# A second PSUM bank for the middle chunk of transposed h in a two-layer graph network

## The chip, the cores and the metric

The kernel runs on one core of a Trainium2 chip. The metric is the device time of one execution in microseconds; the time before is the median of 3 runs. Its engines are TensorE (PE), VectorE (DVE), ScalarE (ACT), GpSimd (POOL) and SyncE (SP), which each work through a queue of their own and wait for each other on semaphores.

## The reference

64 samples with 128 nodes of 384 features go through two layers of graph attention, a residual and a final norm. For each layer:

```python
m_left  = einsum('bsh,oh->bso', h, W_left[l])       # "n" in the kernel, side 0
m_right = einsum('bsh,oh->bso', h, W_right[l])      # side 1
u_left  = einsum('bih,bjh->bij', h, m_left)  / sqrt(H)
u_right = einsum('bih,bjh->bij', h, m_right) / sqrt(H)
u = u_left * (upper triangle of adj, with diagonal) + u_right * (its strict transpose)
e = exp(u) * adj
attention = e / (sum(e) + 1e-10)
h_lin = einsum('bsh,oh->bso', h, W_lin[l]) + b_lin[l]     # the "values"
h = relu(layer_norm(matmul(attention, h_lin)))            # "context", normalised
```

and after both layers `layernorm(x + h)`. All is float32.

## The kernel before

**Tiles.** Four samples form a group (G = 4), 16 groups in all. One group in one layer is a *unit* k, 32 units. Each unit runs in step k of every engine, and its tail (exponential, context, norm) in step k + 1. From k = 1 to 30 the layers alternate: odd k is layer 0 of a new group, even k is layer 1 of an older one. So in an even step (2 to 28) the h that is transposed for unit k + 1 comes straight from the input `x_in`, and in an odd step (3 to 29) it is the normalised result `c_sb` of the first layer. Even steps from 4 on also hold the residual and the final norm of a group that has left the second layer (`residual`, `final_scalars`, `final_apply`); k = 2 has none yet.

Each float32 operand is split in a high and a low part, and a product is three matmuls (`product3`, lines 282 to 284). The features lie in three chunks of 128 (KC = 3).

**A step of TensorE**, written out by hand (lines 416 to 457). `values(q)` multiplies sample q's h with W_lin into bank `ps_v[q % 2]`, `projection(o)` makes one chunk and side of n for all four samples in bank `ps_n[o % 2]`, `context(q)` applies the attention of unit k - 1 (bank `ps_c`), and `scores` makes u (banks `ps_u`). `transposes(c)` turns chunk c of the next unit's h for all four samples, four transposes of 128 x 128, which fill one bank. In the steps that the change touches the order is: values 0, 1, 2; projection 0; context 0; (odd steps: the transposes of adj;) projection 1; context 1; transposes 0; projection 2; context 2; transposes 1; projection 3; context 3; transposes 2; projections 4, 5; values 3; scores. The steps k = 0, 1 and 30 are called `late`: they make the transposes after the projections, with banks of their own (`t_bank`).

**Who reads a chunk.** All three chunks go through the one bank `ps_t`. In an even step ScalarE copies it to the high part `hT_hi` (`h_next`, line 527), and VectorE then subtracts that from the bank to get the low part `hT_lo` (`h_split`, line 781), so the bank is free when VectorE is done (semaphore `dve_tlo`). In an odd step ScalarE alone reads it, into `h_full` with the layer's ReLU (line 533, semaphore `act_h`), and VectorE works on from SBUF. The next chunk's transposes wait for the reader of the one before:

```python
                        elif from_x:
                            need(pe, dve_tlo, 3 * (k + 1) + c)
                        else:
                            need(pe, act_h, 3 * g + c)
```

**What VectorE has ahead of `h_split(0)`** in an even step from 4 on: `n_low(0)` (the low part of projection 0, line 687), `stats(0)`, `residual(2)`, `n_low(1)`, `stats(1)`, `residual(3)`, `final_scalars`; and behind it `n_low(2)`, `stats(2)`, `h_split(1)`, `n_low(3)`. `n_low(o)` waits for ScalarE's `n_high(o)` (line 510), and `projection(o)` waits for `n_low(o - 2)`, which frees its bank. `v_bias(q)` (line 681) reads `ps_v[q % 2]`, adds the bias into `vb` and counts `dve_vb`; `v_bias(1)` stands early in a step, `v_bias(3)` is its last work.

Of the kernel before, what the change touches and what calls it, by code (L numbers as in the profile page):

```python
# [14 lines left out]
def gnn_resnorm_kernel(nc, x, adj, w_left, w_right, w_lin, b_lin, ln_a, ln_b, out):  # L15
# [29 lines left out]
    with ExitStack() as ctx:  # L45
# [3 lines left out]
        def sem(name):  # L49
            return ctx.enter_context(nc.semaphore(name))  # L50
# [48 lines left out]
        def bank(name):  # L99
            return ctx.enter_context(nc.psum_tensor(name, [P, 512], F32))  # L100

        ps_v = [bank(f"ps_v{i}") for i in range(2)]
# [3 lines left out]
        ps_t = bank("ps_t")  # L106

        t_bank = [ps_t, ps_c, ps_v[1]]
        wlin_bank = [ps_u + [ps_n[0]], [ps_c] + ps_v]

        def c_bank(q, k):
# [27 lines left out]
        act_h = sem("act_h")  # L139
# [12 lines left out]
        dve_tlo = sem("dve_tlo")  # L152
        dve_vb = sem("dve_vb")
# [23 lines left out]
        def need(eng, s, n):  # L177
            if n > 0:
                eng.wait_ge(s, n)
# [3 lines left out]
        def layer_of(k):  # L183
            return 0 if k == 0 or (k % 2 and k < NU - 1) else 1

        def group_of(k):
            if k == NU - 1:
                return NG - 1
            return (k + 1) // 2 if layer_of(k) == 0 else k // 2 - 1

        def unit_of(g, layer):
            if layer == 0:
                return max(0, 2 * g - 1)
            return NU - 1 if g == NG - 1 else 2 * g + 2
# [5 lines left out]
        def late(k):  # L200

            return k < 2 or k == NU - 2

        def high_parts(k):

            return sum(1 if layer_of(n) else 3 for n in range(k))
# [72 lines left out]
        def _(pe):  # L279
            def product3(dst, parts, first, last):  # L280
                s_hi, s_lo, m_hi, m_lo = parts
                nc.tensor.matmul(dst, s_hi, m_hi, start=first, stop=False)  # L282
                nc.tensor.matmul(dst, s_hi, m_lo, start=False, stop=False)  # L283
                return nc.tensor.matmul(dst, s_lo, m_hi, start=False, stop=last)  # L284
# [11 lines left out]
            def step(k):  # L296
# [4 lines left out]
                def values(q):  # L301
                    need(pe, dve_vb, 4 * k + q - 1)
                    for c in range(KC):
                        if q == 0:
                            need(pe, dve_tlo, 3 * k + c + 1)
                        last = product3(ps_v[q % 2][:, 0:H],
                                        (hT_hi[hb][:, c, q, :], hT_lo[hb][:, c, q, :],
                                         wlin_hi[layer][:, c, :], wlin_lo[layer][:, c, :]),
                                        c == 0, c == KC - 1)
                    last.then_inc(pe_v, 1)  # L310

                def projection(o):
                    ch, side = divmod(o, 2)
                    if k == 0 and o < 2:
                        pe.wait_ge(dve_wlo, 4 + side)
                    need(pe, dve_nlo, 6 * k + o - 1)
                    for c in range(KC):
                        last = product3(ps_n[o % 2][:, :],
                                        (w_hi[layer][side][:, c, ch * P:(ch + 1) * P],
                                         w_lo[layer][side][:, c, ch * P:(ch + 1) * P],  # L320
                                         hT_hi[hb][:, c, :, :], hT_lo[hb][:, c, :, :]),
                                        c == 0, c == KC - 1)
                    last.then_inc(pe_n, 1)
# [13 lines left out]
                def context(q):  # L337
# [4 lines left out]
                    product3(c_bank(q, k)[:, 0:HV], (e_hi[:, q, :], e_lo[:, q, :], v_hi[pb][:, q, :],  # L342
                                                     v_lo[pb][:, q, :]), True, True).then_inc(pe_c, 1)

                def transposes(c):

                    g = group_of(k + 1)
                    from_x = layer_of(k + 1) == 0
                    src = x_in[g % 2] if from_x else c_sb[unit_of(g, 0) % 2]
                    if c == 0 and from_x:  # L350
                        need(pe, d_x[g % 2], 16 * (g // 2 + 1))
                    if late(k) or k < 0:
                        dst = t_bank[c]
                        if c == 0:
                            need(pe, act_at, (k + 1) // 2)
                        if c == 1:
                            need(pe, act_c, 4 * k)
                            if k == 0:
                                pe.wait_ge(dve_wlo, 8)
                        if c == 2:  # L360
                            need(pe, dve_vb, 4 * (k + 1))
                    else:
                        dst = ps_t
                        if c == 0:
                            need(pe, act_at, (k + 1) // 2 + (k % 2))
                        elif from_x:
                            need(pe, dve_tlo, 3 * (k + 1) + c)
                        else:
                            need(pe, act_h, 3 * g + c)
                    for q in range(G):  # L370
                        if c == 0 and not from_x:
                            if q < 2:
                                need(pe, dve_norm, 2 * g + q + 1)
                            else:
                                need(pe, act_norm, 2 * unit_of(g, 0) + q - 1)
                        last = nc.tensor.transpose(dst[:, q * P:(q + 1) * P],  # L376
                                                   src[:, q, c * P:(c + 1) * P], ident[:, :])
                    last.then_inc(pe_t, 1)
# [11 lines left out]
                if k == -1:  # L390
                    for c in range(KC):
                        transposes(c)
                    wlin_transposes(0, c_sb[0])
                    return
# [34 lines left out]
                if not late(k):  # L429
                    transposes(0)  # L430
# [3 lines left out]
                if not late(k):  # L434
                    transposes(1)
# [5 lines left out]
                projection(4)  # L441
                projection(5)
                if not late(k):
                    values(3)
                if k == 0:
                    wlin_transposes(1, x_res)
# [15 lines left out]
            for k in range(-1, NU + 1):  # L462
                step(k)

        @block.scalar
        def _(act):
# [13 lines left out]
            def step(k):  # L480
# [40 lines left out]
                def h_next(c):  # L521


                    src = t_bank[c] if late(k) or k < 0 else ps_t
                    need(act, pe_t, 3 * (k + 1) + c + 1)
                    if layer_of(k + 1) == 0:
                        nc.scalar.activation(hT_hi[pb][:, c, :, :],
                                             src[:, :].rearrange("p (q i) -> p q i", q=G), ACT.Copy)\
                            .then_inc(act_thi, 1)
                        return  # L530
                    if k == 1 and c == 0:
                        act.wait_ge(d_small, 16 * 4)
                    nc.scalar.activation(h_full[:, c, :], src[:, :], ACT.Relu,
                                         bias=b0_col[:, c:c + 1], scale=a0_col[:, c:c + 1])\
                        .then_inc(act_h, 1)
# [17 lines left out]
                if k == -1:  # L553
                    for c in range(KC):
                        h_next(c)
                    wlin_hi_parts(0)
                    return
# [46 lines left out]
                if not late(k):  # L604
                    h_next(0)
# [3 lines left out]
                if not late(k):  # L609
                    h_next(1)  # L610
# [32 lines left out]
        def _(dve):  # L643
# [12 lines left out]
            def step(k):  # L656
# [109 lines left out]
                def h_split(c):  # L766
                    g = group_of(k + 1)
                    hi = hT_hi[pb][:, c, :, :]
                    if layer_of(k + 1) == 0:
                        src = t_bank[c] if late(k) or k < 0 else ps_t  # L770
                        src = src[:, :].rearrange("p (q i) -> p q i", q=G)
                        need(dve, act_thi, high_parts(k + 1) + c + 1)
                    else:
                        src = h_full[:, c, :].rearrange("p (q i) -> p q i", q=G)
                        if c < 2:
                            need(dve, act_h, 3 * g + c + 1)
                            nc.vector.tensor_copy(hi, src).then_inc(dve_thi, 1)
                            need(dve, dve_thi, 2 * g + c + 1)
                        else:
                            need(dve, act_thi, high_parts(k + 1) + 1)  # L780
                    nc.vector.tensor_tensor(hT_lo[pb][:, c, :, :], src, hi.bitcast(F32),  # L781
                                            ALU.subtract).then_inc(dve_tlo, 1)
# [80 lines left out]
                if not late(k):  # L863
                    h_split(0)
# [197 lines left out]
```

## Time and profile before

| | |
|---|---|
| median of 3 runs | 905.05 us (904.9 to 905.12) |
| the profiled execution | 905.63 us |
| its span in the profile | 903.8 us |
| TensorE busy | 865.6 us (96%) |
| VectorE busy | 611.3 us (68%) |
| ScalarE busy | 406.9 us (45%) |
| GpSimd busy | 377.7 us (42%) |
| mean granted clock of TensorE | 0.986 of 2.4 GHz |

The span runs from the first to the last instruction of the profiled execution, whose own time is a little longer. Matmuls follow each other in a pipeline: the next starts before the one ahead has ended, so distances between starts say how long a stretch took, and the duration of a single matmul doesn't. Weight loads lie beside the matmuls and are a row of their own.

### The profile page before, as it was taken

The page shows a single profiled execution, that of the slowest core. Times are in us where ns is not written, and L with a number is a line of the kernel's source. Part 1 is how long each engine was busy: PE and PEld are TensorE (multiplying, and loading weights), DVE is VectorE, ACT ScalarE, POOL GpSimd, SP SyncE. Part 2 cuts the span into 40 slices and gives each one's busy share as a digit, 9 for nine tenths or more (in the row PEclk, how much of TensorE's full clock was granted, in tenths as well). Part 3 has the DMA queues.
Part 4 walks back from the last instruction along what each step waited for, and adds up shares of the span by engine and source line. Part 5 has one row for each costly group of instructions (what it writes and reads, how often), then busy time and mean ns, then how long its engine had stood idle before and what let it go on. Part 6 is the DMA issues. An engine that isn't in the chain of part 4 may idle for free.

```text
span 903.8 us, 13622 instructions
## 1 busy us (share of the span) xinstructions
PE 865.6 (96%) x4898; PEld 782.3 (87%) x4898; DVE 611.3 (68%) x1344; ACT 406.9 (45%) x780; POOL 377.7 (42%) x409
## 2 busy tenths in 40 slices
PE   8999999999999999999999999999999999999980
PEld 7898989988899898989988899898889988899880
DVE  3546585776757668585776757668585776757767
ACT  3444444445444454544445444444444445444440
POOL 1223454423545244454423545343454423545234
PEclk9999999999999999999999999999999999999995
DMA  9201002030120302112030110302112020110001
GB/s 317 85 1 47 13 21 85 12 106 12 40 78 1 105 13 71 47 31 75 13 106 12 50 69 1 106 12 70 48 35 72 13 71 1 35 37 1 36 0 70
DMA packets 36449, 45.56 MB, mean 50 GB/s; under 512 B 1952, under 2 KB 36256, under 8 KB 36384
## 3 DMA queue, kind: packets, MB, share of 16 engines
q1 hardware_dynamic: 36384, 44.70, 15.1%
q8 instruction: 39, 0.64, 0.3%
q14 instruction: 26, 0.21, 0.1%
HBM read 32.12 MB, written 12.58 MB: 49 GB/s over the span
## 4 chain that ended last, share of the span: by engine, by line
PE 86%; DVE 8%; POOL 2%; ACT 2%; issue 1%; DMA 0%; POOLq 0%; DVEq 0%; ACTq 0%
PE ps_n L284 14%; PE ps_n L282 13%; PE ps_n L283 13%; PE ps_v L282 7%; PE ps_v L284 7%; PE ps_v L283 7%; PE ps_u L284 5%; PE ps_u L282 5%; PE ps_u L283 5%; PE ps_t L376 4%; PE ps_c L284 2%; PE ps_c L282 2%; PE ps_c L283 2%; DVE c_sb L745 1%; DVE hT_lo L781 1%
## 5 line engine op out<-in xcount | busy, mean ns | idle before, releaser
L687 DVE TENSOR_TENSOR n_lo<-ps_n,n_hi 128x512 fp32r<-128x512 f32 x192 | 132.5, 690 | 146.8 <-ACT n_hi L510 146.4
L510 ACT ACTIVATE n_hi<-ps_n 128x512 fp32r<-128x512 f32 x192 | 114.3, 595 | 215.9 <-PE ps_n L284 215.9
L942 POOL TENSOR_TENSOR v_lo<-vb,v_hi 128x384 fp32r<-128x384 f32 x128 | 132.7, 1037 | 186.3 <-ACT v_hi L498 170.2
L282 PE MATMUL ps_v<-wlinT_hi,hT_hi 128*128 128x384 f32 x384 | 129.8, 338 | 3.6 <-DVE wlinT_lo L646 1.9
L284 PE MATMUL ps_v<-wlinT_hi,hT_lo 128*128 128x384 f32 x384 | 129.5, 337 | 0.0
L283 PE MATMUL ps_v<-wlinT_lo,hT_hi 128*128 128x384 f32 x384 | 129.2, 336 | 0.0
L282 PE MATMUL ps_n<-hT_hi,wL_hi 128*128 128x512 f32 x288 | 117.6, 408 | 0.0
L282 PE MATMUL ps_n<-hT_hi,wR_hi 128*128 128x512 f32 x288 | 116.4, 404 | 0.0
L284 PE MATMUL ps_n<-hT_hi,wL_lo 128*128 128x512 f32 x288 | 113.9, 395 | 0.0
L953 POOL TENSOR_TENSOR std<-mv,half 128x4 f32<-128x4 f32 x32 | 32.4, 1012 | 194.3 <-DVE mv L702 194.3
L284 PE MATMUL ps_n<-hT_hi,wR_lo 128*128 128x512 f32 x288 | 113.0, 392 | 0.0
L283 PE MATMUL ps_n<-hT_lo,wL_hi 128*128 128x512 f32 x288 | 112.9, 392 | 0.0
L283 PE MATMUL ps_n<-hT_lo,wR_hi 128*128 128x512 f32 x288 | 112.3, 390 | 0.0
L282 PE MATMUL ps_u<-n_hi,hT_hi 128*128 128x256 f32 x384 | 108.9, 284 | 0.0
L284 PE MATMUL ps_u<-n_hi,hT_lo 128*128 128x256 f32 x384 | 108.6, 283 | 0.0
L283 PE MATMUL ps_u<-n_lo,hT_hi 128*128 128x256 f32 x384 | 108.5, 283 | 0.0
L681 DVE TENSOR_TENSOR vb<-ps_v,b_bc 128x384 f32<-128x384 f32 x128 | 70.7, 553 | 54.4 <-PE ps_v L284 50.8
L498 ACT ACTIVATE v_hi<-vb 128x384 fp32r<-128x384 f32 x128 | 66.7, 522 | 79.9 <-DVE vb L681 78.2
L668 DVE TENSOR_TENSOR um<-ps_u,mask 128x512 f32<-128x512 f32 x64 | 43.9, 686 | 61.5 <-PE ps_u L284 55.8
L282 PEld LDWEIGHTS ps_v<-wlinT_hi,hT_hi 128*128 128x128 f32 x384 | 72.8, 190 | 5.6 <-DVE vb L681 2.3
L283 PEld LDWEIGHTS ps_v<-wlinT_lo,hT_hi 128*128 128x128 f32 x384 | 72.8, 190 | 1.1
L282 PEld LDWEIGHTS ps_u<-n_hi,hT_hi 128*128 128x128 f32 x384 | 73.3, 191 | 0.2
(113 smaller groups left out, 1764.6 us busy)
## 6 DMA issues: line engine op xcount, KB each, us to landing
x_in<-in_x_dram SPq DMA_DIRECT2D x16, 768.0 KB, 4.4
out_dram<-y_out SPq DMA_DIRECT2D x15, 768.0 KB, 3.6
x_res<-in_x_dram SPq DMA_DIRECT2D x14, 768.0 KB, 4.3
adj_in<-in_adj_dram SPq DMA_DIRECT2D x16, 256.0 KB, 2.8
c_sb<-in_L_gnn_W_left_dram SPq DMA_DIRECT2D x2, 576.0 KB, 6.1
y_out<-in_L_gnn_W_right_dram SPq DMA_DIRECT2D x2, 576.0 KB, 6.6
out_dram<-y_out SPq DMA_DIRECT2D x2, 384.0 KB, 2.6
c_sb<-in_L_gnn_W_lin_dram SPq DMA_DIRECT2D x1, 576.0 KB, 5.5
```

Of the source, the lines that this page charges most:

```text
L282: nc.tensor.matmul(dst, s_hi, m_hi, start=first, stop=False)
L283: nc.tensor.matmul(dst, s_hi, m_lo, start=False, stop=False)
L284: return nc.tensor.matmul(dst, s_lo, m_hi, start=False, stop=last)
L376: last = nc.tensor.transpose(dst[:, q * P:(q + 1) * P], src[:, q, c * P:(c + 1) * P], ident[:, :])
L498: nc.scalar.activation(v_hi[n % 2][:, q, 0:H], vb[:, q % 2, :], ACT.Copy)\
L510: nc.scalar.activation(n_hi[:, ch, :, side, :], ps_n[o % 2][:, :].rearrange("p (q i) -> p q i", q=G), ACT.Copy).then_inc(act_nhi, 1)
L668: nc.vector.tensor_tensor(um[:, p].rearrange("p q s i -> p (q s i)"), ps_u[p][:, :], mask[g % 2][:, 2 * p:2 * p + 2].rearrange("p q s i -> ...
L681: nc.vector.tensor_tensor(vb[:, q % 2, :], ps_v[q % 2][:, 0:H], b_bc[:, layer_of(n), :], ALU.add).then_inc(dve_vb, 1)
L687: nc.vector.tensor_tensor(n_lo[:, ch, :, side, :], ps_n[o % 2][:, :].rearrange("p (q i) -> p q i", q=G), n_hi[:, ch, :, side, :].bitcast(F32),
L745: nc.vector.scalar_tensor_tensor(z, z, 0.0, x_of[:, q, :], ALU.max, ALU.add)\
L942: nc.gpsimd.tensor_tensor(v_lo[n % 2][:, q, 0:H], vb[:, q % 2, :], v_hi[n % 2][:, q, 0:H].bitcast(F32), ALU.subtract)\
L953: nc.gpsimd.tensor_tensor(std[:, :], mv[:, :, 1], half[:, :], ALU.pow)\
```

## The change

In the steps that aren't late the second chunk of transposed h goes into `ps_v[1]`, the bank in which the values of samples 1 and 3 are made, and the first and the third chunk stay in `ps_t`. The second chunk's transposes wait for `v_bias(1)`, the third's for the reader of the first, and `values(3)`, which writes `ps_v[1]` again, for the reader of the second. Readers take the bank from the same table. The late steps stay as they are. No instruction is added or left out on any engine, and every queue keeps its order.

```diff
+        mid_bank = [ps_t, ps_v[1], ps_t]
...
+                def mid_bank_read(chunks):
+
+                    if layer_of(k + 1) == 0:
+                        need(pe, dve_tlo, 3 * (k + 1) + chunks)
+                    else:
+                        need(pe, act_h, 3 * group_of(k + 1) + chunks)
+
                 def transposes(c):
...
                     else:
-                        dst = ps_t
+                        dst = mid_bank[c]
                         if c == 0:
                             need(pe, act_at, (k + 1) // 2 + (k % 2))
-                        elif from_x:
-                            need(pe, dve_tlo, 3 * (k + 1) + c)
+                        elif c == 1:
+                            need(pe, dve_vb, 4 * k + 2)
                         else:
-                            need(pe, act_h, 3 * g + c)
+                            mid_bank_read(1)
...
                 if not late(k):
+                    mid_bank_read(2)
                     values(3)
...
-                    src = t_bank[c] if late(k) or k < 0 else ps_t
+                    src = t_bank[c] if late(k) or k < 0 else mid_bank[c]
```

The last pair of lines stands twice, in `h_next` of ScalarE and in `h_split` of VectorE.

TensorE's queue in an even step, from the end of `context(2)` over `transposes(1)` and `projection(3)` to `transposes(2)`, with the semaphores that an instruction waits for. Before:

```order
L282 MATMUL ps_c<-v_hi,e_hi 128x386 [waits act_vhi,act_c,pool_vlo,pool_elo]
...
L376 MATMUL ps_t<-ident,x_in 128x128 [waits dve_tlo]
L376 MATMUL ps_t<-ident,x_in 128x128 x3
L282 MATMUL ps_n<-hT_hi,wR_hi 128x512 [waits dve_nlo]
...
L376 MATMUL ps_t<-ident,x_in 128x128 [waits dve_tlo]
L376 MATMUL ps_t<-ident,x_in 128x128 x3
```

The same place of the change (its lines are numbered 8 higher here, 1 higher in `product3`):

```order
L283 MATMUL ps_c<-v_hi,e_hi 128x386 [waits act_vhi,act_c,pool_vlo,pool_elo]
...
L384 MATMUL ps_v<-ident,x_in 128x128 [waits dve_vb]
L384 MATMUL ps_v<-ident,x_in 128x128 x3
L283 MATMUL ps_n<-hT_hi,wR_hi 128x512 [waits dve_nlo]
...
L384 MATMUL ps_t<-ident,x_in 128x128 [waits dve_tlo]
L384 MATMUL ps_t<-ident,x_in 128x128 x3
```

The second chunk's transposes stand where they stood, but write `ps_v` and wait for `dve_vb` in place of `dve_tlo`; the third's wait for `dve_tlo` as before, for a count lower by one.

TensorE's queue at the end of the same step, from the last matmuls of `projection(5)` over `values(3)` to the scores. Before:

```order
L284 MATMUL ps_n<-hT_hi,wR_lo 128x512
L282 MATMUL ps_v<-wlinT_hi,hT_hi 128x384 [waits dve_vb]
L283 MATMUL ps_v<-wlinT_lo,hT_hi 128x384
L284 MATMUL ps_v<-wlinT_hi,hT_lo 128x384
...
L282 MATMUL ps_u<-n_hi,hT_hi 128x256 [waits dve_um,dve_nlo]
```

And in the change:

```order
L285 MATMUL ps_n<-hT_hi,wR_lo 128x512
L283 MATMUL ps_v<-wlinT_hi,hT_hi 128x384 [waits dve_vb,dve_tlo]
L284 MATMUL ps_v<-wlinT_lo,hT_hi 128x384
L285 MATMUL ps_v<-wlinT_hi,hT_lo 128x384
...
L283 MATMUL ps_u<-n_hi,hT_hi 128x256 [waits dve_um,dve_nlo]
```

The first matmul of `values(3)` waits for one semaphore more, `dve_tlo`; nothing has moved.

## Rows read from the trace of the kernel before

**Rows 1.** The page: its first lines, and the chain that ended last by engine.

```profile
span 903.8 us, 13622 instructions
...
PE 865.6 (96%) x4898; PEld 782.3 (87%) x4898; DVE 611.3 (68%) x1344; ACT 406.9 (45%) x780; POOL 377.7 (42%) x409
...
PE 86%; DVE 8%; POOL 2%; ACT 2%; issue 1%; DMA 0%; POOLq 0%; DVEq 0%; ACTq 0%
```

**Rows 2.** Waits of TensorE: us in total, times, longest us.

```profile
PE ps_t L376 <- DVE hT_lo L781: 7.2, 13, 0.6
```

**Rows 3.** Timeline of TensorE, first and last of 13: start, us, [idle <-releaser].

```profile
134.39 0.66 PE L376 MATMUL ps_t<-ident,x_in 128*128 128x128 f32 x4 [0.55 <-DVE hT_lo L781]
...
783.99 0.66 PE L376 MATMUL ps_t<-ident,x_in 128*128 128x128 f32 x4 [0.55 <-DVE hT_lo L781]
```

**Rows 4.** Chain that ended last, 238 to 244 us (k = 8).

```profile
238.55 0.61 ACT n_hi L510
...
239.18 0.69 DVE n_lo L687
...
242.01 0.60 DVE hT_lo L781
```

**Rows 5.** Timeline of TensorE, step k = 8.

```profile
239.25 0.48 PE L282 MATMUL ps_n<-hT_hi,wL_hi 128*128 128x512 f32 x1
...
241.18 0.40 PE L284 MATMUL ps_n<-hT_hi,wL_lo 128*128 128x512 f32 x1
241.41 0.34 PE L282 MATMUL ps_c<-v_hi,e_hi 128*128 128x386 f32 x1
...
241.76 0.34 PE L284 MATMUL ps_c<-v_hi,e_lo 128*128 128x386 f32 x1
242.66 0.65 PE L376 MATMUL ps_t<-ident,x_in 128*128 128x128 f32 x4 [0.55 <-DVE hT_lo L781]
243.07 0.48 PE L282 MATMUL ps_n<-hT_hi,wR_hi 128*128 128x512 f32 x1
...
246.12 0.48 PE L282 MATMUL ps_n<-hT_hi,wL_hi 128*128 128x512 f32 x1
```

**Rows 6.** Timeline of TensorE, step k = 2.

```profile
77.63 0.48 PE L282 MATMUL ps_n<-hT_hi,wL_hi 128*128 128x512 f32 x1
...
80.68 0.47 PE L282 MATMUL ps_n<-hT_hi,wR_hi 128*128 128x512 f32 x1
```

**Rows 7.** Timeline of VectorE, step k = 8.

```profile
232.66 0.55 DVE L681 TENSOR_TENSOR vb<-ps_v,b_bc 128x384 f32<-128x384 f32 x1
...
242.52 0.68 DVE L687 TENSOR_TENSOR n_lo<-ps_n,n_hi 128x512 fp32r<-128x512 f32 x1
243.12 0.55 DVE L694 BATCH_NORM_STATS2 bn<-c_sb 128x6 f32<-128x384 f32 x1
243.98 0.69 DVE L781 TENSOR_TENSOR hT_lo<-ps_t,hT_hi 128x512 fp32r<-128x512 f32 x1 [0.31 <-ACT hT_hi L527]
...
251.37 0.69 DVE L687 TENSOR_TENSOR n_lo<-ps_n,n_hi 128x512 fp32r<-128x512 f32 x1
```

**Rows 8.** Timeline of ScalarE, step k = 8.

```profile
243.35 0.60 ACT L527 ACTIVATE hT_hi<-ps_t 128x512 fp32r<-128x512 f32 x1 [0.72 <-PE ps_t L376]
```

**Rows 9.** Timeline of TensorE, end of step k = 8.

```profile
250.33 0.33 PE L282 MATMUL ps_v<-wlinT_hi,hT_hi 128*128 128x384 f32 x1
...
253.34 0.28 PE L282 MATMUL ps_u<-n_hi,hT_hi 128*128 128x256 f32 x1
```

**Rows 10.** Timelines of ScalarE and TensorE, step k = 7.

```profile
216.12 0.78 ACT L533 ACTIVATE h_full<-ps_t,b_col,a_col 128x512 f32<-128x512 f32 x1
...
223.10 0.33 PE L282 MATMUL ps_v<-wlinT_hi,hT_hi 128*128 128x384 f32 x1
```

**Rows 11.** Windows: busy us (count) of PE, PEld, DVE, ACT, POOL; then PEclk.

```profile
208.00:262.00 54.00, 53.45 (x305) 48.35 (x304) 37.62 (x83) 24.84 (x49) 23.33 (x26) 1.00 0.16 49
804.00:858.00 54.00, 54.00 (x304) 48.57 (x303) 38.39 (x85) 26.20 (x50) 23.71 (x26) 1.00 0.04 16
```

More of the change, by code:

```diff
@@ L769, in h_split @@
                     if layer_of(k + 1) == 0:
-                        src = t_bank[c] if late(k) or k < 0 else ps_t
+                        src = t_bank[c] if late(k) or k < 0 else mid_bank[c]
                         src = src[:, :].rearrange("p (q i) -> p q i", q=G)
```

## The prediction

> **What bounds the kernel now.** The page comes first: TensorE is busy in 865.6 of 903.8 us (96%), and the chain that ended last runs through TensorE for 86% of the span and through VectorE for 8% [rows 1]. So a microsecond counts only if TensorE gets it back, and VectorE has some places at which it holds TensorE up. Next the waits of TensorE: one entry stands above all others, the transposes of line 376 waiting for the `hT_lo` subtraction of line 781, 13 times, 7.2 us together [rows 2]. The timeline of TensorE shows the first of them at 134.39 us and the last at 783.99 us [rows 3]. That is one in every second step from k = 4 to k = 28, 13 steps, with (783.99 - 134.39) / 12 = 54.13 us from one to the next, and each shows 0.55 to 0.56 us of idle time. k = 2, the 14th step of this kind, has none.
>
> The chain of waits says what is late [rows 4]. `n_high(1)` on ScalarE (238.55) releases `n_low(1)` on VectorE (239.18), and behind it VectorE works without a break: statistics, the residual of the fourth sample, the scalars of the final norm, and only then `h_split(0)` (242.01 to 242.61). That is the subtraction that reads chunk 0 out of `ps_t`, and chunk 1 may not be written there before it is over, so `transposes(1)` starts at 242.66 [rows 5]. k = 2 has no final norm to do, and so no wait.
>
> **What the wait costs.** The idle entry says 0.55 us, but the starts on TensorE say more. From the first matmul of `projection(2)` to the first of `projection(3)` are 243.07 - 239.25 = 3.82 us where the wait is, and 246.12 - 243.07 = 3.05 us for the next, alike piece without one [rows 5]. In k = 2, with the same instructions and no wait, it is 80.68 - 77.63 = 3.05 us [rows 6]. So the wait costs 0.77 us of TensorE's time. The idle entry is shorter because it counts from the modelled end of the last matmul (241.76 + 0.34 = 242.10), while in a stream the next one would have started 0.18 us after its start (the pace from 241.41 to 241.76, two starts), at 241.94: that is 0.72 us of the 0.77, and the other 0.05 us go in the block of transposes.
>
> The two readings give 13 x 0.55 = 7.2 us and 13 x 0.77 = 10.0 us. I take the second, since the distance between starts is what the step loses. The Trainium skill, "TensorE: Matmul & The Clock Gate", section "Single matmul latency", puts the constant of an isolated matmul at about 166 ns beyond its columns when the clock is full, which a stream hides. By it a wait would cost 0.55 + 0.17 = 0.72 us, an estimate from that page, and the 13 waits 9.4 us; the trace agrees with its direction and has 0.77.
>
> **The change part by part.** *Removed*: `transposes(1)` no longer waits for the reading of chunk 0. *Added in its place*: it waits for `v_bias(1)`, the read of `ps_v[1]` of the second sample. VectorE did that at 232.66, 0.55 us long, over 8.7 us before the 241.94 at which the transposes would now start [rows 7]. This wait costs nothing; were its cover gone, it would cost what the old one does.
>
> *Moved*: the reading of chunk 0 is now asked for by `transposes(2)`. It is over at 242.61 [rows 4]; `transposes(2)` comes just ahead of the `projection(4)` that started at 246.12, which will be 245.35, and the transposes 0.4 us ahead of that (243.07 - 242.66), 245.0 [rows 5]. So 2.4 us of slack remain, and the stall isn't handed on.
>
> *Added*: `values(3)` waits for the reading of chunk 1. Before, the second `hT_hi` copy started at 243.35 and `h_split(1)` at 243.98, 0.69 us long [rows 7, 8]. With the transposes 0.7 us earlier the copy is over early, and `h_split(1)` starts when VectorE is free of the statistics at 243.12 + 0.55 = 243.67, so it ends at about 244.4. `values(3)` started at 250.33 [rows 9] and will want to at 249.56: 5.2 us of slack. In the steps with h of the first layer, ScalarE alone reads the chunk (216.12, 0.78 us) and `values(3)` starts at 223.10, 6.2 us after [rows 10]. The queue of TensorE behind `values(3)` is the scores, the end of the step; nothing waits, so they don't either. One more semaphore on the first matmul of `values(3)` is costed at nothing: the first matmul of each `context` has four, and it starts 241.41 - 241.18 = 0.23 us after the one ahead of it, which is the projection's own pace [rows 5]. Bounds of this: below, 0, as one wait more can't gain; above, 28 times the 0.05 us that the released block of transposes lost beside its idle time, 1.4 us. I take 0, the pace of the row with four waits.
>
> **What is late next.** VectorE does the same work as before, so the work behind the old wait must still come in time. `n_low(2)` started at 242.52, straight behind `h_split(0)` [rows 7]; it is needed by `projection(4)` at 245.35 and is over by 243.21, with 2.1 us to spare. From there VectorE waited for ScalarE and TensorE again, so it moves up with them. The tightest place I find is `n_low(5)`: 251.37 + 0.69 = 252.06, against `scores(0, (2,))` at 253.34 [rows 7, 9], 1.3 us. Its whole queue begins with an `n_low(4)` that TensorE sets, so it should move up by the same 0.77 us. Even if it stayed, 0.5 us would remain.
>
> The clock doesn't matter here. A stretch of 54 us with the wait in it was granted 1.00, and so was the last full one, where TensorE's row shows 54.00 busy us of 54 [rows 11]. The start, the end and the late steps k = 0, 1 and 30 are not touched.
>
> **The sum.** 13 x 0.77 = 10.0 us off the profiled span of 903.8 gives 893.8 us. The profiled execution took 905.63 us, 1.8 us more than its span, and the median of the runs is 905.05, 0.6 us under it. With the same 1.2 us between span and median the time is **895.0 us**, 1.1% less.
>
> **The rivals.**
> *Only the idle time comes back.* 7.2 us, so 897.9 us. For it: it is what the wait entry says. Against it: k = 2 and the piece after the wait both run 3.05 us [rows 5, 6].
> *The wait moves, and nothing is gained.* The VectorE queue between `n_low(1)` and `h_split(0)` might truly set the pace of the step; TensorE would then stop 0.77 us at `projection(4)` or at `scores(0, (2,))` instead: 905.0 us. It decides from 2.1 us (or 0.5 to 1.3 us) more delay on VectorE. For it: VectorE works without a break for 3.4 us ahead of the wait [rows 4]. Against it: those slacks, and VectorE is idle again before the second `hT_hi` is ready. The same page of the Trainium skill, in "HAM oscillation", tells of a matmul kernel to which double-buffering PSUM "gave no further gain"; there the waits were for transfers, here the wait entry names the reader of the bank.
> *`values(3)` waits, and it gets slower.* In 28 steps the fourth sample's values now hang on the readers of chunk 1. With w us of wait in each, the time is 895.0 + 28 w, above 905.05 + 0.2% from w = 0.42, which needs `h_split(1)` and its like 5.6 us later than I have them; w = 0.6 would give 911.8 us. For it: `h_split(1)` stands in the very queue of VectorE that is late today. Against it: 5.2 and 6.2 us of slack.
>
> **How the numbers follow.** Forecast (all of the 0.77 us back) 0.85; only the idle time, or 1 to 3 us lost on new small waits, 0.08; the wait moves, 0.04; slower by `values(3)` 0.03. The range takes the first two: its lower end 0.8 us under the forecast, since some of the 13 waits may have cost 0.8 us rather than 0.77, and since runs differ by 0.2 us; its upper end at the idle-only case of 897.9 with 0.3 us on it. About 0.2% (1.8 us) is what a measurement of this kernel tells from no change. Faster is the sum of the first two cases, 0.93; same 0.04; slower 0.03.
>
> **What would show it.** Right: the wait of line 376's transposes for `hT_lo` gone from TensorE's waits (13 entries fewer), projection-to-projection 3.05 us in every step, the same stage coming each 53.36 us instead of 54.13, `hT_hi` of chunk 1 starting about 0.7 us after `c_copy(2)` began, and no wait at `values(3)`. Wrong: a new entry of `ps_v` or `ps_n` waiting for `hT_lo`, `h_full` or `n_lo`; a granted clock under 1.00 in the middle stages; or a period that shrank by only 0.55 us.

## The result and the profile after

The change takes 895.59 us (median; 895.18 to 896.3) against 905.09 us for the kernel before: the ratio is 0.9896, with a 95% interval of 0.9879 to 0.9913, so it is 1.0% faster. (905.05 us, from which the forecast was worked out, is the median of three of these runs of the kernel before, 905.09 that of four.) The forecast was 895.0 us within 894.2 to 898.2.

The first lines of the page after and the chain that ended last by engine, beside [rows 1]:

```profile
span 893.5 us, 13650 instructions
...
PE 862.3 (97%) x4898; PEld 782.4 (88%) x4898; DVE 610.2 (68%) x1344; ACT 406.3 (45%) x780; POOL 377.7 (42%) x409
...
PE 94%; DVE 3%; POOL 1%; issue 1%; ACT 1%; POOLq 0%; DVEq 0%
```

The span is 10.3 us shorter than before. TensorE's share of the chain that ended last rose from 86% to 94%, VectorE's fell from 8% to 3%. TensorE's waits, beside [rows 2] (us in total, times, longest):

```profile
PE ps_v L283 <- DVE wlinT_lo L655: 2.0, 1, 2.0
PE ps_v L283 <- DVE vb L690: 1.7, 2, 0.8
...
PE ps_t L394 <- DVE hT_lo L790: 0.6, 1, 0.6
...
PE ps_n L283 <- DVE n_lo L696: 0.4, 1, 0.4
```

The entry of [rows 2], 13 waits of 7.2 us together, is gone. What is left stands once or twice in the run, at its start and end. The last of these rows is new, 0.4 us in step 0; the part on why the prediction was right comes back to it.

The page after also counts 28 instructions more than [rows 1], 13650 and 13622. They are semaphore waits in TensorE's queue, one in each of the 28 steps in which `values(3)` has its second wait, so "No instruction is added or left out on any engine" isn't true of the queue, though it is of the work: TensorE has 4898 matmuls and as many weight loads in both.

TensorE in step k = 8 after the change, the piece of [rows 5] and the end of [rows 9] (start us, us, engine, line, operation). Line 384 is the transposes' and line 283 the first matmul's of a product:

```profile
237.50 0.48 PE L283 MATMUL ps_n<-hT_hi,wL_hi 128*128 128x512 f32 x1
...
240.01 0.34 PE L285 MATMUL ps_c<-v_hi,e_lo 128*128 128x386 f32 x1
240.19 0.60 PE L384 MATMUL ps_v<-ident,x_in 128*128 128x128 f32 x4
240.55 0.47 PE L283 MATMUL ps_n<-hT_hi,wR_hi 128*128 128x512 f32 x1
...
243.23 0.60 PE L384 MATMUL ps_t<-ident,x_in 128*128 128x128 f32 x4
243.59 0.48 PE L283 MATMUL ps_n<-hT_hi,wL_hi 128*128 128x512 f32 x1
...
247.80 0.33 PE L283 MATMUL ps_v<-wlinT_hi,hT_hi 128*128 128x384 f32 x1
...
250.81 0.28 PE L283 MATMUL ps_u<-n_hi,hT_hi 128*128 128x256 f32 x1
```

`transposes(1)` starts 0.18 us after the last matmul of `context(2)`, and the two pieces are 240.55 - 237.50 = 3.05 and 243.59 - 240.55 = 3.04 us, where the first was 3.82. `values(3)` starts at 247.80, 0.23 us after the matmul ahead of it (247.57), the projection's own pace, so its added wait cost nothing. VectorE in the same step, beside [rows 7]:

```profile
230.91 0.54 DVE L690 TENSOR_TENSOR vb<-ps_v,b_bc 128x384 f32<-128x384 f32 x1
...
240.17 0.69 DVE L790 TENSOR_TENSOR hT_lo<-ps_t,hT_hi 128x512 fp32r<-128x512 f32 x1
240.77 0.68 DVE L696 TENSOR_TENSOR n_lo<-ps_n,n_hi 128x512 fp32r<-128x512 f32 x1
241.37 0.55 DVE L703 BATCH_NORM_STATS2 bn<-c_sb 128x6 f32<-128x384 f32 x1
241.83 0.67 DVE L790 TENSOR_TENSOR hT_lo<-ps_v,hT_hi 128x512 fp32r<-128x512 f32 x1
243.53 0.69 DVE L696 TENSOR_TENSOR n_lo<-ps_n,n_hi 128x512 fp32r<-128x512 f32 x1 [1.03 <-ACT n_hi L519]
...
248.84 0.68 DVE L696 TENSOR_TENSOR n_lo<-ps_n,n_hi 128x512 fp32r<-128x512 f32 x1
```

It works in the old order at the old pace: `h_split(0)` now starts 0.02 us before the transposes of the next chunk (240.17 and 240.19), and they no longer care. `h_split(1)`, now reading `ps_v`, ends at 241.83 + 0.67 = 242.50, and `values(3)` starts 5.3 us later. ScalarE, beside [rows 8], has the second copy without idle time ahead of it:

```profile
240.39 0.49 ACT L512 ACTIVATE c_sb<-ps_c 128x386 f32<-128x386 f32 x1
240.83 0.60 ACT L536 ACTIVATE hT_hi<-ps_v 128x512 fp32r<-128x512 f32 x1
```

The second chunk's transposes in the first and the last of the 13 steps, beside [rows 3]:

```profile
133.49 0.60 PE L384 MATMUL ps_v<-ident,x_in 128*128 128x128 f32 x4
...
773.73 0.60 PE L384 MATMUL ps_v<-ident,x_in 128*128 128x128 f32 x4
```

(773.73 - 133.49) / 12 = 53.35 us from one to the next, against 54.13 before: each wait was worth 0.78 us, and 13 of them 10.1 us. Laid side by side matmul by matmul from the adj transposes of step 0 on, the two traces part by 10.04 us at the second chunk's transposes, 0.77 us each, and by 0.1 us in the matmuls of the projections, which start up to 0.01 us closer in places. TensorE's row has no hole any more, and the clock stayed where it was, beside [rows 11] (windows: length, busy us of PE, PEld, DVE, ACT, POOL, then the granted clock):

```profile
206.00:259.00 53.00, 53.00 (x304) 48.24 (x303) 37.40 (x83) 24.91 (x48) 23.14 (x25) 1.00 0.16 50
```

### The profile page after: what moved, and what is told of

Read it like the earlier page. It is cut to its first block, busy times and chain, and to the rows that moved or that the text cites. A ratio compares the mean times of both kernels' runs of the same rounds, so it can differ in the third digit from the quotient of the medians.

```text
span 893.5 us, 13650 instructions
## 1 busy us (share of the span) xinstructions
PE 862.3 (97%) x4898; PEld 782.4 (88%) x4898; DVE 610.2 (68%) x1344; ACT 406.3 (45%) x780; POOL 377.7 (42%) x409
## 4 chain that ended last, share of the span: by engine, by line
PE 94%; DVE 3%; POOL 1%; issue 1%; ACT 1%; POOLq 0%; DVEq 0%
PE ps_n L285 15%; PE ps_n L283 15%; PE ps_n L284 15%; PE ps_v L283 7%; PE ps_v L285 7%; PE ps_v L284 7%; PE ps_u L285 5%; PE ps_u L283 5%; PE ps_u L284 5%; PE ps_t L384 3%; PE ps_c L285 2%; PE ps_c L283 2%; PE ps_c L284 2%; PE ps_v L384 1%; PE ps_t L394 1%
## 5 line engine op out<-in xcount | busy, mean ns | idle before, releaser
L284 PEld LDWEIGHTS ps_u<-n_lo,hT_hi 128*128 128x128 f32 x384 | 73.4, 191 | 0.1
```

## The experiments

Each kernel ran beside the kernel before on the same chip. The device time of a run also holds its start, whose length differs from run to run: the transposes of adj in step 0, all of whose work is alike in these kernels, start between 36.5 and 38.9 us. They belong to step 0, which no edit touches. So for each profiled execution the table also gives the *rest*, which is the span (known to 0.1 us) less the start of those transposes. It repeats to 0.1 us among the kernels without the 13 waits, and to 0.3 us among the three that have them as before. The ratio of each kernel is to runs of the kernel before in its own series, whose median was between 905.09 and 906.19 us.

| kernel | median us | ratio to before (95%) | start | rest | rest less that of before |
|---|---|---|---|---|---|
| before | 905.09 | 1 | 36.76 | 867.04 | |
| the change | 895.59 | 0.9896 (0.9879 to 0.9913) | 36.57 | 856.93 | -10.11 |
| second bank in even steps only | 895.96 | 0.9898 (0.9883 to 0.9913) | 38.20 | 856.90 | -10.14 |
| second bank in odd steps only | 905.77 | 1.0004 (0.9995 to 1.0013) | 36.98 | 867.02 | -0.02 |
| one bank, `h_split(0)` earlier | 896.18 | 0.9900 (0.9884 to 0.9917) | 36.60 | 856.90 | -10.14 |
| third chunk in `ps_v[1]` | 905.75 | 1.0001 (0.9991 to 1.0010) | 36.47 | 866.73 | -0.31 |
| chunks 0 and 2 in `ps_v[1]` | 896.06 | 0.9886 (0.9872 to 0.9901) | 37.42 | 856.88 | -10.16 |
| the change + 2 statistics | 896.92 | 0.9901 (0.9886 to 0.9916) | 37.44 | 856.86 | -10.18 |
| the change + 6 statistics | 905.08 | 0.9987 (0.9977 to 0.9996) | 37.74 | 865.56 | -1.48 |
| before + 2 statistics | 917.97 | 1.0132 (1.0115 to 1.0149) | 36.86 | 878.54 | +11.50 |
| the change again | 896.42 | 0.9898 (0.9883 to 0.9913) | 37.45 | 856.85 | -10.19 |
| the change + `h_split(0)` earlier | 896.42 | 0.9893 (0.9878 to 0.9908) | 37.58 | 856.92 | -10.12 |
| the change + `v_bias(0)` first | 894.88 | 0.9874 (0.9858 to 0.9891) | 38.90 | 854.90 | -12.14 |

### One half of the steps alone

```diff
-        mid_bank = [ps_t, ps_v[1], ps_t]
+        def mid_bank(k, c):
+            return ps_v[1] if c == 1 and k % 2 == 0 else ps_t
...
-                        elif c == 1:
-                            need(pe, dve_vb, 4 * k + 2)
-                        else:
-                            mid_bank_read(1)
+                        elif k % 2 == 0:
+                            if c == 1:
+                                need(pe, dve_vb, 4 * k + 2)
+                            else:
+                                mid_bank_read(1)
+                        else:
+                            mid_bank_read(c)
...
-                    mid_bank_read(2)
+                    if k % 2 == 0:
+                        mid_bank_read(2)
                     values(3)
```

Readers take the bank from `mid_bank(k, c)` too. That is the kernel for the even steps; the one for the odd steps has `k % 2` in place of `k % 2 == 0`.

> The second bank is used only in the even steps (h from x, where the 13 waits stood); odd steps keep all three chunks in ps_t, as before. Theory (all of the gain is the 13 waits for h_split(0), 0.77 to 0.78 us each): 895.6 us, ratio to before 0.989 to 0.990, like the full change, and no wait of the transposes. Rival (some of the gain comes from the odd steps, where chunk 1 no longer waits for h_full): between 896.5 and 905.

> The second bank is used only in the odd steps (normalised first layer); even steps keep all three chunks in ps_t. Theory: 905.1 us, ratio 1.000 within 0.1%, and the 13 waits of the transposes for hT_lo, 7.2 us together, are all still there. Rival (values(3) pays for its new wait in the odd steps): above 906; rival (odd steps gained): under 904.

The even steps alone give all of it: a rest of 856.90 us, and 0.9898. The odd steps alone give nothing: 867.02 us, and 1.0004. Their waits of TensorE:

```profile
PE ps_t L388 <- DVE hT_lo L795: 7.2, 13, 0.6
```

The 13 waits are there in full. And `values(3)`, which in each kernel waits for the new reader in its own half of the steps, costs nothing in either.

### The same gain without a second bank

```diff
+                if not late(k):
+                    h_split(0)
                 if final is not None:
                     residual(3, final)
                     final_scalars(final)
-                if not late(k):
-                    h_split(0)
```

> The kernel before with its one bank; on VectorE alone h_split(0) is moved ahead of residual(3) and final_scalars. Theory (the bank is only kept by VectorE's queue: residual, statistics and scalars, 242.01 - 240.34 = 1.67 us, stand between the statistics and the subtraction): h_split(0) starts at about 240.3 and ends at about 240.95 in step 8, before the 241.94 at which the transposes want the bank, so the time is that of the change, 895.6 us (ratio 0.989 to 0.990), without a second bank. Rival (the transposes wait for the bank for some other cause than that queue, or what is moved behind is then late, at rstd or n_low(2)): 898 to 905.

The rest is 856.90 us, that of the change within 0.1 us, with all three chunks in `ps_t`. TensorE's `transposes(1)` and VectorE in step k = 8 of this kernel:

```profile
240.22 0.60 PE L376 MATMUL ps_t<-ident,x_in 128*128 128x128 f32 x4
```

```profile
238.07 0.55 DVE L694 BATCH_NORM_STATS2 bn<-c_sb 128x6 f32<-128x384 f32 x1
238.53 0.67 DVE L781 TENSOR_TENSOR hT_lo<-ps_t,hT_hi 128x512 fp32r<-128x512 f32 x1
239.12 0.55 DVE L745 SCALAR_TENSOR_TENSOR c_sb<-c_sb,x_res 128x384 f32<-128x384 f32 x1
239.71 0.56 DVE L748 BATCH_NORM_STATS2 fbn<-c_sb 128x6 f32<-128x384 f32 x1
240.30 0.38 DVE L753 BATCH_NORM_AGGREGATE fmv<-fbn 128x2 f32<-128x6 f32 x4
240.72 0.17 DVE L755 TENSOR_SCALAR fvar<-fmv 128x4 f32<-128x4 f32 x1
240.79 0.68 DVE L687 TENSOR_TENSOR n_lo<-ps_n,n_hi 128x512 fp32r<-128x512 f32 x1
```

The subtraction (line 781) is over at 239.20, 1.0 us before `transposes(1)` writes the bank again (240.22, without idle time), and the residual, its statistics and the scalars that stood ahead of it now stand behind. `n_low(2)` starts at 240.79, as in the change (240.77). So the bank was not what was short; it was only held by a subtraction queued behind 1.67 us of work for another group.

### Which chunk needs the other bank

The third chunk in `ps_v[1]` in place of the second:

```diff
-        mid_bank = [ps_t, ps_v[1], ps_t]
+        mid_bank = [ps_t, ps_t, ps_v[1]]
...
-                    mid_bank_read(2)
+                    mid_bank_read(3)
                     values(3)
```

(`transposes(1)` waits for the reader of chunk 0 again, `transposes(2)` for `v_bias(1)`.)

> The third chunk goes into ps_v[1] in place of the second, and values(3) waits for the third's reader. Theory (it is chunk 1 that waits for chunk 0's reader; the third's transposes had 2.4 us of slack): the 13 waits stay and the time is 905.1 us, ratio 1.000 within 0.1%; values(3) has some 2 us of slack to the third chunk's reader and doesn't wait. Rival (a second bank relieves the whole row of chunks, whichever uses it): 895.6 to 900. Rival (values(3) now waits): above 906.

```profile
PE ps_t L384 <- DVE hT_lo L790: 7.3, 13, 0.6
```

As expected the 13 waits stay, and the ratio is 1.0001. The rest is 0.3 us shorter than before. The trace shows where: not at the transposes, which are as late as before, but in the matmuls of the projections, which in some steps start up to 0.01 us closer to each other, 0.4 us in the whole run. Why they do isn't shown; it is far below what the runs' times can tell.

The other way round, chunks 0 and 2 in `ps_v[1]` and chunk 1 alone in `ps_t`:

```diff
-        mid_bank = [ps_t, ps_v[1], ps_t]
+        mid_bank = [ps_v[1], ps_t, ps_v[1]]
...
-                    mid_bank_read(2)
+                    mid_bank_read(3)
                     values(3)
```

(The waits move with the banks: `transposes(0)` waits for `v_bias(1)`, `transposes(1)` for the earlier readers of `ps_t`, `transposes(2)` for the reader of chunk 0 as in the change.)

> Chunks 0 and 2 go into ps_v[1] and chunk 1 alone into ps_t; values(3) waits for the reader of chunk 2, the last of the three. Theory: chunk 1 is again in another bank than chunk 0, so the 13 waits are gone; the third chunk's low part ends at 245.09 + 0.66 = 245.75 and values(3) wants to start at about 247.8, which leaves 2.0 us. So 895.6 us, ratio 0.989 to 0.991, like the change. Rival (values(3) waits for the reader, which is behind the aggregate in VectorE's queue): slower than the change by 28 times the wait, 897 to 911.

The waits are gone and the rest is 856.88 us; the ratio, 0.9886, lies just under the 0.989 that was expected. TensorE's `values(3)` and the third chunk's low part on VectorE in step k = 8:

```profile
248.64 0.33 PE L283 MATMUL ps_v<-wlinT_hi,hT_hi 128*128 128x384 f32 x1
```

```profile
245.94 0.66 DVE L791 TENSOR_TENSOR hT_lo<-ps_v,hT_hi 128x512 fp32r<-128x512 f32 x1
```

The read ends at 246.60, 2.0 us ahead of `values(3)`. Of the banks, what matters is only that chunk 1 has another than chunk 0, and even the latest reader leaves `values(3)` alone.

### How much slack the change leaves, and how little there was

Both take more statistics of 128x384, which nothing reads, ahead of `h_split(0)` on VectorE in the 13 steps with a final norm (2 or 6 of them, on the change or on the kernel before):

```diff
                     final_scalars(final)
+                    for i in range(2 if not late(k) else 0):
+                        nc.vector.bn_stats(spare[:, i, :], c_sb[unit_of(final, 1) % 2][:, 3, 0:H])
                 if not late(k):
                     h_split(0)
```

> The kernel before, with the same two statistics ahead of h_split(0). Theory (the wait of chunk 1 is the end of VectorE's queue and is exposed in full): the 13 waits grow from 0.55 to about 1.5 us, and the time by 13 x 0.96 = 12.5 us to 917.6, ratio 1.014. Rival (part of the 0.55 us is something fixed, as a semaphore's latency, and the queue is late by less): 906 to 914.

> The change, with two more statistics of 128x384 on VectorE (into a spare tile, nothing reads them) ahead of h_split(0) in the 13 steps that hold a final norm. They take about 2 x 0.48 = 0.96 us each time. Theory (after the change this stretch of VectorE has 2.1 us of slack to projection(4), and VectorE is idle for 1.03 us ahead of n_low(3)): no change, 895.6 us, ratio to the kernel before 0.989 to 0.991, no wait for n_lo or hT_lo. Rival (VectorE's queue sets the pace and the wait has only moved): up to 13 x 0.96 = 12.5 us more, 908.

> The change, with six more statistics at the same place, about 2.8 to 2.9 us each time. Theory (the slack ends at 2.1 us for n_low(2) against projection(4), and at 2.4 us for h_split(0) against transposes(2)): small waits at both come up, together with the refill of the stream about 0.8 us in each of 13 steps, 10.6 us, so 906 us (range 902 to 912), ratio 1.000. Rival (more slack than I have worked out, as the step can shift): under 900. Rival (no slack at all): 895.6 + 13 x 2.8 = 932.

The kernel before pays for all of it at the transposes. Its waits grew from 7.2 us to 19.2, by 0.92 us each:

```profile
PE ps_t L377 <- DVE hT_lo L782: 19.2, 13, 1.5
```

The two statistics delay `h_split(0)` by 0.93 us (241.01 to 241.94 in the row below), 0.03 us less than expected. The rest grew by 11.5 us and not by 12: laid side by side with the kernel before, 11.97 us are lost at the transposes, and some 0.5 us come back in the matmuls of the projections, which again start up to 0.01 us closer in places.

The change takes the same two statistics for nothing: the rest is 856.86 us. VectorE there:

```profile
241.01 1.01 DVE L874 BATCH_NORM_STATS2 spare<-c_sb 128x6 f32<-128x384 f32 x2
241.94 0.67 DVE L791 TENSOR_TENSOR hT_lo<-ps_t,hT_hi 128x512 fp32r<-128x512 f32 x1
242.53 0.68 DVE L697 TENSOR_TENSOR n_lo<-ps_n,n_hi 128x512 fp32r<-128x512 f32 x1
243.13 0.55 DVE L704 BATCH_NORM_STATS2 bn<-c_sb 128x6 f32<-128x384 f32 x1
243.60 0.67 DVE L791 TENSOR_TENSOR hT_lo<-ps_v,hT_hi 128x512 fp32r<-128x512 f32 x1
244.38 0.69 DVE L697 TENSOR_TENSOR n_lo<-ps_n,n_hi 128x512 fp32r<-128x512 f32 x1
```

The block ahead of `n_low(3)` (244.38), which waited for ScalarE with 1.03 us of idle time in the change, is now nearly full, and what stands behind it makes no wait. With six statistics the slack is used up. TensorE and VectorE in step k = 8:

```profile
243.02 0.47 PE L284 MATMUL ps_n<-hT_hi,wR_hi 128*128 128x512 f32 x1
...
245.53 0.34 PE L286 MATMUL ps_c<-v_hi,e_lo 128*128 128x386 f32 x1
246.14 0.66 PE L385 MATMUL ps_t<-ident,x_in 128*128 128x128 f32 x4 [0.27 <-DVE hT_lo L791]
246.74 0.50 PE L284 MATMUL ps_n<-hT_hi,wL_hi 128*128 128x512 f32 x1
```

```profile
246.74 0.19 PEld L284 LDWEIGHTS ps_n<-hT_hi,wL_hi 128*128 128x128 f32 x1 [0.18 <-DVE n_lo L697]
```

```profile
242.65 2.85 DVE L874 BATCH_NORM_STATS2 spare<-c_sb 128x6 f32<-128x384 f32 x6
245.41 0.67 DVE L791 TENSOR_TENSOR hT_lo<-ps_t,hT_hi 128x512 fp32r<-128x512 f32 x1
246.00 0.68 DVE L697 TENSOR_TENSOR n_lo<-ps_n,n_hi 128x512 fp32r<-128x512 f32 x1
```

From 243.02 to 246.74 are 3.72 us in place of 3.05: 0.67 us lost, 13 times 8.7 us, and the rest is 8.6 us above the change. That is less than the 10.6 us I expected. `n_low(2)` ends at 246.00 + 0.68 = 246.68 and `projection(4)` starts at 246.74. It was due at 243.02 + 3.05 = 246.07, so it lost about what it came late by (`n_low(2)` is 0.61 us behind that), and the refill of the stream that I had put into my 0.8 us was not lost on top. The likely reason is that the transposes ahead of it kept TensorE's stream going; no run separates this. TensorE's waits of this run say 0.27 us, 13 times, at `transposes(2)`, and none is entered for the matmul of `projection(4)`; its wait for `n_lo`, 0.18 us, stands at the weight load ahead of it (the `PEld` row above):

```profile
PE ps_t L385 <- DVE hT_lo L791: 3.5, 13, 0.3
```

So 3.5 us in the table of waits stand beside 8.6 us of time. The slack of 2.1 us at `projection(4)` was sized right: 2.76 us of delay (245.41 - 242.65) less 2.1 are 0.66.

### Both remedies, and one more queue of the same kind

The second bank and the earlier `h_split(0)` together, beside the change once more:

> The change itself once more, so that the two kernels below have it beside them on the same chip: 895.6 us, ratio to the kernel before 0.9896 within 0.1%.

> The second bank and the earlier h_split(0) together. Theory (both remedies take away the same 13 waits): nothing more than either alone, within 0.1% of the change, ratio 0.989 to 0.990. Rival (each also frees something of its own): under 894.

With both the rest is 856.92 us, and that of the change once more 856.85: the two remedies take away the same waits. The forecast ratio of the repeat, 0.9896 within 0.1%, was met with 0.9898.

The trace after the change shows two more waits of TensorE behind a queue of VectorE, 0.83 us each, in steps 1 and 2 (the `vb` row above, at 42.23 and 70.18 us). `v_bias(0)`, which frees a bank for `values(2)`, stands behind `masked(0)`, which waits for GpSimd's masks:

```diff
+                if k in (1, 2):
+                    v_bias(0)
                 if before:
                     masked(0)
-                v_bias(0)
+                if k not in (1, 2):
+                    v_bias(0)
```

> The change, and in steps 1 and 2 VectorE's v_bias(0) stands ahead of masked(0). The trace after the change shows two waits of TensorE in those steps, 0.83 us each, for v_bias(0), which stands in VectorE's queue behind masked(0), and that waits for GpSimd's masks (2.79 us idle until 68.4 us in step 2). The same kind of queue as the one behind the 13 waits. Theory: both waits go, with about 0.2 us of refill each, 2.0 us off the change, ratio to the change 0.9977. Rival (the exponential, now 0.5 us later, holds up context(0), or the waits come up elsewhere): no gain.

VectorE in step 2 of this kernel:

```profile
69.15 0.56 DVE L690 TENSOR_TENSOR vb<-ps_v,b_bc 128x384 f32<-128x384 f32 x1 [2.11 <-PE ps_v L285]
69.83 0.69 DVE L677 TENSOR_TENSOR um<-ps_u,mask 128x512 f32<-128x512 f32 x1
```

`v_bias(0)` (line 690) starts as soon as the values are there, both waits are gone from TensorE's rows, and the rest is 854.90 us, 2.0 us under the change: 1.0 us for each entry of 0.83 us. The median is 1.5 us under that of the change in the same series (894.88 and 896.42), and each of its four runs is shorter than each of the change's four, but the two ratios' intervals overlap. The 2.0 us are shown by the trace; the times alone only point the same way. The start of its profiled execution was the longest of all (38.90 us); a stretch of it ran at the lower of TensorE's two clock levels (1.2 of 2.4 GHz), right behind a wait of 1.76 us for `n_lo` (a window with the columns as above):

```profile
23.00:26.00 3.00, 3.00 (x8) 2.34 (x7) 0.71 (x2) 1.01 (x2) 0.87 (x1) 0.50 0.02 9
```

## Why the prediction was right

**The wait and its cause.** Right: the 13 waits are gone, the even steps give all the gain, and moving `h_split(0)` alone gives it as well.

**Its price.** I had the choice between the idle time (0.55 us, 7.2 us in all) and the distance of starts (0.77 us, 10.0 us). The distance was right, with 0.77 us at each transpose block, 0.78 us in the period and 10.1 us in the rest. The first rival, 897.9 us, is out. The estimate of 0.72 us from the Trainium skill's constant in "Single matmul latency" ("TensorE: Matmul & The Clock Gate") agrees with what the start of the first transpose lost (242.66 - 241.94); the 0.05 us that the block of transposes lost behind it isn't in that constant, and the measured 0.77 us decides.

**The sum.** 895.0 us against 895.59, 0.6 us off. The span of the profiled execution was forecast as 893.8 us and was 893.5, of which 0.2 us came from a shorter start (36.57 in place of 36.76). The term that was off is the 1.2 us from the profiled span to the median of the runs, which came out as 2.1: before, the median lay 0.6 us under the profiled run, and here it lies 0.4 us above its 895.18. The start, which differs by more than that from run to run, is the likely reason, but the unprofiled runs don't show it.

**The added waits.** Right, with each added semaphore wait an instruction that cost no time: `v_bias(1)` is over at 230.91 + 0.54, 8.7 us early; `values(3)` has 5.3 us of slack where 5.2 was worked out; even with chunk 2's reader it has 2.0.

**What is late next.** Right in place and size: 2.1 us at `projection(4)`. The rival that the wait moves needed more delay than there is; with 2.76 us put in by hand it did come up there. `n_low(5)` moved up with the rest: it ends at 249.52, 1.3 us ahead of the scores that need it (250.81), as before.

**What missed.** I said the second `hT_hi` copy would start about 0.7 us after `c_copy(2)` began. It starts 0.44 us after (240.39 and 240.83): ScalarE isn't held up by the transposes, its own copy is what it waits for. It had no bearing on the time. I also named a new wait of `ps_n` for `n_lo` as a sign against me. One came up, 0.4 us in step 0, but it stands in the start, ahead of all that the change touches: in the profiles of the experiments it is between 0.3 and 1.9 us or missing, and the two kernels with one bank have it too, with 0.3 (`h_split(0)` earlier) and 1.0 us (before + 2 statistics). And the price that I had for the experiment with six statistics, 10.6 us, was nearly a quarter above the 8.6 measured, since I charged a refill that wasn't lost.

## What to carry to other kernels

Price a wait of TensorE by the distance between the starts around it against the same piece without the wait; the idle entry was 0.55 us of 0.77 here, 0.83 of 1.0 at `v_bias(0)`, and 0.27 of 0.67 where a late `n_lo` came behind a late transpose, whose own wait stood at the weight load. When a buffer is waited for, look at what its last reader is queued behind: here one line moved on the reader's engine was worth as much as a second bank, to 0.1 us, and the two together no more. Before a second buffer goes to a place that another product uses, subtract the last read from the next write in the trace: 5 us of slack were free, and 2 us too.

## What the runs showed of the hardware

Step 0 ends at a different time in each execution: its adj transposes started between 36.47 and 38.90 us, while the rest of the run repeated to about 0.1 us (856.85 to 856.93 us in the seven executions that have neither the 13 waits nor a new one, and the old order in steps 1 and 2). The part of the scatter of a time that comes from the start can so be taken off with one row of the trace. Two things differ in that start. TensorE's wait for `n_lo` in step 0 is between nothing and 1.9 us long. And in three of the thirteen profiled executions the granted clock was 0.50 for a while: from 12 to 14 us in the kernel before and with chunks 0 and 2 in `ps_v[1]`, from 23 to 26 us with `v_bias(0)` first. There it fell behind a wait of 1.76 us, but a wait of 1.9 us at the same place (the change + 2 statistics) had no such fall behind it, so the wait alone doesn't decide it.

In the steady part the granted clock was 1.00 with the 13 waits ([rows 11]) and 1.00 without them (in the window of 53 us above, with the engine's row full).
